# Attention with running maxima: the order of maximum tiles and score pairs on TensorE inside a cycle

**Profiler page.** The page is one execution under the profiler, slowest core; times in us unless marked ns, Lnnn a source line. Parts: engine busy times, 40 slices in busy tenths (PEclk is TensorE's granted clock), DMA queues, the critical chain, the costliest instruction groups (busy, mean ns, idle before and its releaser), DMA issues. The chain is left out here.

```text
span 1812.6 us, 25778 instructions
## 1 busy us (share of the span) xinstructions
PE 1737.1 (96%) x8624; PEld 1133.6 (63%) x8624; DVE 1037.1 (57%) x1514; ACT 776.1 (43%) x852; POOL 982.4 (54%) x385
## 2 busy tenths in 40 slices
PE   7899999979999999999999999999848999999999
PEld 6788888855555555555555555554236888888887
DVE  5434444528777777777777777777964262222222
ACT  4122222203555655556555565556613333333331
POOL 3000000116889888898888888888935054444441
PEclk9999999987999999999999999999979899999999
DMA  8476665558342432423323333322023032223210
GB/s 267 148 233 192 192 192 192 170 159 197 83 107 59 103 95 67 107 65 100 90 77 96 79 86 90 90 80 76 24 71 117 23 116 94 96 100 103 93 69 24
DMA packets 106720, 200.40 MB, mean 111 GB/s; under 512 B 9472, under 2 KB 42240, under 8 KB 98480
## 3 DMA queue, kind: packets, MB, share of 16 engines
q1 hardware_dynamic: 55328, 146.08, 28.4%
q10 hardware_dynamic: 50976, 52.43, 8.6%
q0 software_dynamic: 368, 1.25, 0.2%
HBM read 142.32 MB, written 57.41 MB: 110 GB/s over the span
## 5 line engine op out<-in xcount | busy, mean ns | idle before, releaser
L760 POOL TENSOR_TENSOR pool_sum<-pool_sum,prob 128x1024 f32<-128x1024 f32 x304 | 729.1, 2399 | 60.3 <-ACT prob L794 34.1
L950 DVE TENSOR_REDUCE mx<-psum 128x1 f32<-128x512 f32 x976 | 610.2, 684 | 196.4 <-PE psum L851 194.2
L794 ACT ACTIVATE prob<-psum 128x1024 f32<-128x1024 f32 x512 | 504.3, 1023 | 342.9 <-PE psum L882 333.0
L851 PE MATMUL psum<-ks,qmax 96*128 96x512 f32 x976 | 380.9, 441 | 15.2 <-DMA ks<-kl_scratch 13.5
L863 PE MATMUL psum<-prob,vh 128*32 128x512 f32 x2048 | 335.8, 599 | 0.9 <-ACT prob L794 0.9
L882 PE MATMUL psum<-qexp,ks 98*128 98x512 f32 x1024 | 325.5, 401 | 7.8 <-ACT prob L794 7.8
L863 PE MATMUL psum<-prob,ones 128*32 128x512 f32 x704 | 332.6, 598 | 0.0
L851 PEld LDWEIGHTS psum<-ks,qmax 96*128 96x128 f32 x976 | 186.1, 191 | 225.4 <-issue 137.4
L1109 POOL TENSOR_TENSOR bl<-raw,bh 128x2048 fp32r<-128x2048 f32 x38 | 175.2, 4613 | 268.4 <-ACT bh L1105 268.4
L882 PEld LDWEIGHTS psum<-qexp,ks 98*128 98x128 f32 x1024 | 185.8, 190 | 52.8 <-ACT prob L794 18.6
L863 PEld LDWEIGHTS psum<-prob,vh 128*32 128x32 f32 x2048 | 77.1, 109 | 174.9 <-issue 127.0
(11 more groups left out here) (153 smaller groups left out, 1985.6 us busy)
## 6 DMA issues: line engine op xcount, KB each, us to landing
ks<-kh_scratch SPq DMA_DIRECT2D x128, 256.0 KB, 4.1
kh_scratch<-khi ACTq DMA_DIRECT2D x16, 1024.0 KB, 4.2
kl_scratch<-klo ACTq DMA_DIRECT2D x16, 1024.0 KB, 6.3
v_scratch<-vsb ACTq DMA_DIRECT2D x16, 1024.0 KB, 5.1
ks<-kl_scratch SPq DMA_DIRECT2D x64, 256.0 KB, 4.7
vh<-v_scratch SPq DMA_DIRECT2D x16, 1024.0 KB, 4.9
raw<-w1T_dram SPq DMA_DIRECT2D x16, 1024.0 KB, 5.3
raw<-w2T_dram SPq DMA_DIRECT2D x16, 1024.0 KB, 5.3
```

Source lines behind the costliest of these rows:

```text
L760: eng.tensor_tensor(pool_sum[u][:, :, :], so_far, pair, ALU.add).then_inc(pool_added, 1)
L794: eng.activation(prob[:, at:at + 2, :], psum[:, 2 * b:2 * b + 2, :], ACT.Exp)\
L851: ins = eng.matmul(psum[:, bank, :], qmax[n][0:3 * E, qt * P:(qt + 1) * P], ks[n][0:3 * E, kc * CH:(kc + 1) * CH], start=True, stop=True)
L950: ins = eng.tensor_reduce(mx[:, qt, kc:kc + 1], psum[:, RING[at[2]], :], AX.X, ALU.max)
```

**Starting point.**

- time, median of 3: 1815.7 us
- profiled execution, its own time: 1814.43 us
- span of the profile: 1812.6 us
- TensorE busy (whole span): 1737.1 us, 96%
- VectorE, ScalarE, GpSimd busy: 57%, 43%, 54%
- 700 to 800 us, in the attention: TensorE busy: 99.70 of 100.00 us, granted clock 1.00
- the same stretch: VectorE, ScalarE, GpSimd busy: 74.30, 59.35, 83.99 us

**Reference program.**

```python
q = (Q @ Wq + bq).reshape(B, L, H, E)      # L = 512, H = 16, E = 32
k = (K @ Wk + bk).reshape(B, S, H, E)      # S = 8192
v = (V @ Wv + bv).reshape(B, S, H, E)
scores = jnp.einsum('blhe,bshe->bhls', q, k)
A = jax.nn.softmax(scale * scores, axis=-1)
out = jnp.einsum('bhls,bshd->blhd', A, v).reshape(B, L, H * E)
return out @ We + be
```

**Patch.** The six maximum tiles of a cycle are dealt out differently between the score pairs; nothing else changes. Before, the order was one tile, pair, two tiles, pair, two tiles, pair, one tile, then pv. After, it is three tiles, pair, pair, one tile, pair, two tiles, then pv. In the last cycle of a head, with two pairs and four tiles, the order goes from one tile, pair, two tiles, pair, one tile to three tiles, pair, pair, one tile.

```diff
         pairs = [("st", p) for p in range(c * CYCLE, min(PAIRS, (c + 1) * CYCLE))]
-        cuts = [mine[0:1], mine[1:3], mine[3:5], mine[5:]]
+        cuts = [mine[0:3], mine[3:3], mine[3:4], mine[4:]]
         for n, pair in enumerate(pairs):
             out += cuts[n] + [pair]
         for cut in cuts[len(pairs):]:
             out += cut
```

**Forecast.** TensorE was taken to set the time, newly waiting for the exponential that frees the third pair's banks: a cycle of 5.56 us against 4.97, 149 x 0.59 = 88 us more, so 1904 us, between 1886 and 1922.

**Outcome.** The edit cost 6.8% of the run time.

The changed kernel takes 1937.67 us as the median of four runs, against 1815.63 us; the ratio is 1.0683, with a 95% interval of 1.0665 to 1.0702. One of the four runs of the kernel before was a slow one (3415.34 us), and the ratio leaves it out. The changed kernel is 122 us slower. The prediction had the direction and the main wait right and the size wrong: it had 88 us, with 1922 us as the upper bound.

The account below looks back on a forecast made before the run.

Parts of the forecast that it names:

- the direction: Whole kernel: slower by over 2%, at a chance of 0.94; within 2% had 0.04 and faster by over 2% had 0.02.
- the main wait: In a cycle on TensorE: the third pair, ready 0.7 us after the first, stands until 1.98 us after it.
- which wait appears, and in how many cycles: Attention cycles with three pairs and six tiles: TensorE waits for the first pair's exponential in 149, 0.59 us more each.
- that work neither comes nor goes: Whole kernel: the change adds and removes no work; no size given.
- The forecast cycle: One attention cycle on TensorE after the change: 5.56 us, against 4.97 before, so 0.59 us more.
- 1.98 us behind the first: Third pair's start in a cycle: 1.98 us after the first pair, and it can hardly start sooner.
- The sum: One new cycle: first pair at 0.70 us, third at 2.68, first pv product at 3.71, pv 1.85 more: 5.56 us.
- that VectorE adds no wait: In a cycle: VectorE has emptied the ring by the first pv product and adds no wait of its own.
- that TensorE's clock stays: In the attention: TensorE's granted clock was taken as 1.00, with no term for a change.
- The strongest way to the other side: Third pair not held by the exponential: cycle keeps its length, 16 us go, about 1799 us; no separate chance given.
- the short wait for a ring bank: Between second and third pair before the change: about 0.11 us a cycle, 149 x 0.11 = 16 us if it went.

**Why the prediction was right about the cause and wrong about the size.**

**The main cause, shown.** The change makes the kernel 122 us slower (1937.7 against 1815.6 us) because TensorE stands in every cycle until ScalarE's exponential of the first score pair has freed the two banks that the third pair needs. Before, a pair and four maximum tiles between them covered that time; after, a pair and one tile. In the regular cycles this wait makes 96 of the 122 us; most of the rest, given below, is lost where heads meet.

Three measurements show the cause. With the first exponential halved (0.60 in place of 1.02 us) and the order left as changed, the third pair came 0.42 us sooner and the kernel took 1857.5 us. With more tiles between the first pair and the third, six in a cycle as before, the cycle gets shorter, in heads 4 to 13 from 5.67 us with one tile to 5.45 with two, 5.22 with three and 4.98 with the four of before. The kernel took 1882.0 us with two tiles there and 1839.3 with three. In the other heads it goes from 5.52 to 5.29, 5.09 and 4.97 us. So a step is about one tile's 0.23 us in heads 4 to 13, and 0.23, 0.20 and 0.12 us in the others, where with three tiles TensorE's matmuls show no idle time before the third pair any more. And the third pair starts 0.05 us behind the end of the exponential in all orders with fewer than four tiles, against 0.14 or 0.29 us before.

The Trainium skill, page "ScalarE: Activation LUTs", section "What ACT_TABLE_LOAD costs", gives an activation with immediate scale and bias 186 ns plus 0.833 ns for each element of a row, an estimate of 0.61 and 1.04 us for 512 and 1024; the traces have 0.60 and 1.02.

**Right: which wait appears, and in how many cycles.** The forecast was that the third pair would be bound by the exponential, in 149 cycles. The trace agrees: in all 149 the third pair starts 0.05 us behind the exponential. It agrees also in that work neither comes nor goes.

**The length of a cycle, off by a little, with three errors that partly cancel.** The forecast cycle was 5.56 us. Heads are counted from 0; ScalarE runs heads 4 to 13 in a loop, and the others are written out. Measured are 5.52 us in the 49 cycles of heads 0 to 3 and 14, and 5.67 in the 100 of heads 4 to 13: 49 x 0.55 + 100 x 0.69 is 96 us, where 88 were forecast.
- The third pair was put 1.98 us behind the first, as it stood in the kernel before. It was not bound there: what was read was a distance filled with work, and an upper limit. Once bound, it was 1.88 us in one kind of head and 1.73 in the other. The last head of the kernel before already showed a held pair starting 0.05 us behind its exponential, and not 0.14.
- The first matmul behind the wait, and the first behind the pv products, is followed by the next only after 0.34 us and not 0.23 (837.27 to 837.84 is two matmuls in 0.57 us). The sum counted three tiles in front of the first pair as 0.70 us and they take 0.80 (840.26 to 841.06), and it was short by 0.1 us again behind the wait: 0.2 us in all. The 0.34 us stood in the trace of the kernel before, from the first tile of a cycle to its first pair (800.74 to 801.08).
- The two kinds of heads were missed. In ScalarE's loop the exponential starts 0.19 us behind the end of its pair, in code written out 0.04. With ScalarE's loop written out the changed kernel took 1921.4 us, 16 us less; the same edit on the kernel before gave 1814.7, no difference. The latency was in both kernels, and it became part of the time only when TensorE began to wait for it.

**Wrong: that VectorE adds no wait.** That step was worked out for the middle of a head and holds there. Where heads meet it fails. The first cycle of a head has no pv products, so five tiles come in a row and wait for VectorE's reductions (0.75 and 0.41 us of idle weight loads). At a head's end the third of three tiles in a row waits for VectorE's copy of the negated maxima. A head without a clock drop and outside ScalarE's loop grew by 61.86 - 55.80 = 6.06 us, while ten cycles at 0.55 give 5.5. The remainder of about 0.5 us is made up of 0.3 in a head's first two cycles and 0.4 at its end, less 0.2 in the one cycle that also takes up the sums. In 15 heads that is 8 us. No run has taken VectorE's waits away alone, so their share in it is argued from these places.

**Wrong: that TensorE's clock stays.** The prediction took the granted clock of 1.00 as given, a term of 0 us, and this is the largest piece that it lacked. At the start of head 7 TensorE was busy for 5.85 of 7.40 us, and then ran for 3.4 us at 1.2 GHz, and so in each of the eight heads from the eighth on that have maxima to make; a head with such a drop is 1.6 us longer. There is also a drop of 6.8 us in head 4, and the slow stretch at the start of the attention is 41 us long and not 34. What the lengths of the heads leave over comes to 3.3 us in head 0, 2.5 in head 4 and 1.56 in each of the eight, about 18 us. Of these the 3.3 us are the least certain, as the slow stretch also differs at one order: 34 us in the kernel before, and 31 in the same kernel with ScalarE's loop written out. With the old order in the first and last cycle of each head alone the kernel took 1907.4 us, with no drop left between heads although the cycles inside were still 5.67 us. So the drops come from what happens where heads meet. Idle time there does not explain all of it: at the starts of heads 5 and 6 TensorE was busy for the same 5.85 of 7.40 us, and the clock stayed. What decides between those and the later ones is open. The Trainium skill, page "TensorE: Matmul & The Clock Gate", section "A second HAM failure mode: psum-queue depth-cycling", describes a kernel whose short pauses between groups of matmuls over PSUM banks let the clock swing between its two levels. The trace agrees in part: the clock swings, with drops of 3.4 us where heads meet, but it stays up in the cycles between, each of them idle for 0.58 us.

The three pieces are 96 + 8 + 18 = 122 us, as measured. The last two were read off the lengths of the heads, so the sum shows where the time lies and is no separate check. Without the clock's 18 us the time would be about 1920 us, an estimate, and that lies just below the upper bound of 1922.

**The strongest way to the other side** was that the third pair isn't held at all and only the short wait for a ring bank goes, giving 1799 us. That short wait did mostly go: between 700 and 1200 us weight loads waited 9.3 us for VectorE's reductions (16 times), against 30.2 us (99 times) before. But the pair is held in every cycle.

**What to carry to other kernels.**

Where a producer alternates between two buffers, count the work between the use of a buffer and its reuse, and compare it with the whole trip: the end of the production, the consumer's start, its duration and the release. Here the old order put 1.99 us, of which 0.11 was a short wait for a ring bank, over a trip of 1.73 to 1.88 us. So the margin was 0.11 to 0.26 us, half a tile to one, and a single tile moved out of it cost 1.3% (1839.3 us). When an engine at full load gets a new wait, look as well at the places where the schedule is irregular (here a head's first and last cycle, 8 us), and leave room in the range for its clock (here 18 us), since both lie outside a sum made from one regular cycle.

**What the runs showed of the hardware that was not expected.**

- A wait on a register's value put ScalarE's start 0.15 us later (0.19 in place of 0.04 us behind the matmul) in a loop than in code written out; the trace has two register operations in between. It cost 16 us where TensorE waited for it, and nothing (ratio 0.9997) where it didn't.
- The clock did not fall in cycles that were idle for 0.58 of 5.67 us, but where heads meet, and in a pattern: in the changed kernel not at the starts of heads 5 and 6, and then for 3.4 us at each of the next eight. With ScalarE's loop written out it dropped for 6.8 us at every second start of a head. TensorE was busy for the same 5.85 of 7.40 us at a start with a drop and at one without. Why some starts and not others is open.
